# Three orders in a state-space layer: decay and B copy on ScalarE, B rows on TensorE, a normalisation on VectorE

### What does this kernel compute?

```python
def _L1_attn_ref(x, W_in, conv_w, conv_b, W_delta, b_delta, W_B, W_C, W_out, A_log, D):
    x_gate, x_in = jnp.split(x @ W_in, 2, axis=-1)
    x_in = jax.nn.silu(x_gate) * x_in
    ...                                      # causal convolution of 4 taps along time, per channel
    delta = jax.nn.softplus(x @ W_delta + b_delta)
    Bm = x @ W_B
    Cm = x @ W_C
    A = -jnp.exp(A_log)

    def step(h, inputs):
        d_t, b_t, c_t, xt = inputs
        dA = jnp.exp(d_t[..., None] * A)
        h = dA * h + (d_t * xt)[..., None] * b_t[:, None, :]
        y_t = jnp.einsum('bn,bdn->bd', c_t, h)
        return (h, y_t)
    ...                                      # scan over the 512 tokens, 16 states, 256 channels
    y = jnp.swapaxes(ys, 0, 1) + D * x_in
    return y @ W_out
```

### Which lines change?

Three orders are changed; no instruction is added or taken away. VectorE normalises the second batch before the first batch's rates. ScalarE makes the decay of a step first and then copies the B row of two steps later. TensorE spreads the B rows right behind the C row, ahead of the side work and the output product; the bound of that loop is one lower, so that a row keeps its place among the steps apart from the move.

```diff
@@ VectorE, before the steps
+            normalise(nc.vector, 1)
             dve.wait_ge(consts_ready, 4)
             rates(0)
             dve.wait_ge(xc_ready, HALVES)
             nc.vector.memset(decay[:, :, :, 0:1], 0.0).then_inc(zeros_ready, 1)
-            normalise(nc.vector, 1)
@@ ScalarE, in the steps
             for i in range(N_STEPS):
                 b, n = divmod(i, DS)
-                if i + COPY_LEAD < N_STEPS:
-                    copy_b(i + COPY_LEAD)
                 if n == 0:
                     act.wait_ge(rate_ready, b + 1)
                 if i >= 2:
                     act.wait_ge(state_ready, i - 1)
                 for half in range(HALVES):
                     last = nc.scalar.activation(decay[:, i % 2, half, 1:], rate[:, b % 2, half, 1:], ACT.Exp,
                                                 scale=a_neg[:, half, n:n + 1])
                 last.then_inc(decay_ready, 1)
+                if i + COPY_LEAD < N_STEPS:
+                    copy_b(i + COPY_LEAD)
@@ TensorE, in the steps
                 pe.wait_ge(seen_ready, i + 1)
                 if i + 1 < N_STEPS:
                     spread_c(i + 1)
+                while spread < min(i + B_LEAD, N_STEPS):
+                    spread_b(spread)
+                    spread += 1
                 if b + 1 < B:
                     for j in PE_SIDE.get(n, ()):
...
                 for half in range(HALVES):
                     last = mm(p_out[:], w_out[:, half, :], seen[:, i % 2, half, :], start=False,
                               stop=(n == DS - 1 and half == HALVES - 1))
                 last.then_inc(out_psum, 1)
-                while spread < min(i + B_LEAD + 1, N_STEPS):
-                    spread_b(spread)
-                    spread += 1
```

### What did one profiled run look like?

How to read it: one execution, slowest core, us unless ns; L and a number is a source line. 1 busy time by engine, 2 the same in 40 slices (tenths; PEclk the granted TensorE clock), 3 DMA queues, 4 the chain that set the end, 5 groups by cost and what they waited for, 6 DMA issues and landing times. The chain is left out here.

```text
span 799.3 us, 11177 instructions
## 1 busy us (share of the span) xinstructions
PE 597.7 (75%) x3709; PEld 375.5 (47%) x3709; DVE 554.8 (69%) x901; ACT 383.3 (48%) x722; POOL 354.3 (44%) x251
## 2 busy tenths in 40 slices
PE   2379999999975298828488888888876555888881
PEld 0136556555635298713133333333322254887770
DVE  7586687777705645445699999999999766454443
ACT  3035666656662043328377677578554112333332
POOL 6213050320000267732647757756775003777771
PEclk9998999999995589968599999999999855999996
DMA  3713031130002511220000000000000070111115
GB/s 91 239 45 118 3 122 39 56 108 2 3 1 85 215 37 49 47 64 0 0 0 1 0 0 1 0 0 1 0 1 0 20 270 16 47 46 46 46 46 169
DMA packets 34525, 40.69 MB, mean 51 GB/s; under 512 B 3888, under 2 KB 29808, under 8 KB 34352
## 3 DMA queue, kind: packets, MB, share of 16 engines
q1 hardware_dynamic: 29632, 30.74, 11.5%
q0 software_dynamic: 4608, 9.19, 4.3%
q10 hardware_dynamic: 240, 0.20, 0.1%
HBM read 20.12 MB, written 7.21 MB: 34 GB/s over the span
## 5 line engine op out<-in xcount | busy, mean ns | idle before, releaser
L1323 POOL TENSOR_TENSOR m_inflow<-m_dx,m_b_all 128x1024 f32<-128x1024 f32 x64 | 149.6, 2352 | 58.5 <-ACT m_b_all L1402 58.2
L1288 DVE TENSOR_TENSOR_SCAN m_state<-m_decay,m_inflow 128x1024 f32<-128x1024 f32 x64 | 145.8, 2280 | 10.4 <-ACT m_decay L1431 7.3
L987 POOL DMA_INDIRECT f_xs<-f_tokens,f_token x62 | 66.8, 1077 | 182.7 <-DVE f_token L868 164.4
L351 DVE TENSOR_REDUCE a_row_max<-a_mx 128x2 f32<-128x256 f32 (+3 forms) x128 | 102.3, 820 | 45.9 <-PE a_mx L636 45.5
L492 ACT ACTIVATE a_probs<-a_st 128x512 f32<-128x512 f32 x160 | 91.8, 596 | 69.9 <-PE a_st L608 67.9
L1539 PE MATMUL m_out<-m_seen,pack_later_f 128*128 128x512 f32 x256 | 123.6, 607 | 0.0
L1431 ACT ACTIVATE m_decay<-m_rate,m_a_neg 128x511 f32<-128x511 f32 x128 | 83.5, 689 | 3.4 <-DVE m_state L1288 3.4
L1001 POOL DMA_INDIRECT f_pair_y<-f_y,f_pair x62 | 68.4, 1103 | 30.9 <-ACT f_y L959 19.6
L898 DVE TENSOR_TENSOR f_hid<-f_sg,f_p_u 128x384 f32<-128x384 f32 x62 | 34.4, 554 | 68.6 <-PE f_p_u L1064 68.6
L634 PE MATMUL a_mx<-a_KA,a_QA 96*128 96x128 bf16 (+3 forms) x256 | 66.7, 314 | 16.2 <-DMA a_QA<-a_parts 12.1
L1277 DVE TENSOR_TENSOR m_seen<-m_state,m_c 128x1024 f32<-128x1024 f32 x64 | 76.7, 1198 | 0.7 <-PE m_c L1495 0.5
(11 more groups left out here) (209 smaller groups left out, 1055.0 us busy)
## 6 DMA issues: line engine op xcount, KB each, us to landing
f_w_all<-in_f_w SPq DMA_DIRECT2D x16, 576.0 KB, 7.5
a_QA<-a_parts SPq DMA_DIRECT2D x44, 128.0 KB
a_KA<-a_parts SPq DMA_DIRECT2D x44, 128.0 KB
f_back<-f_pair_y SPq DMA_DIRECT2D x12, 256.0 KB, 4.0
f_tokens<-f_xn SPq DMA_DIRECT2D x8, 256.0 KB, 2.3
pack_later_bf<-in_later_bf SPq DMA_DIRECT2D x1, 1056.0 KB, 7.5
x_sb<-in_x SPq DMA_DIRECT2D x4, 256.0 KB, 4.6
out<-x_sb SPq DMA_DIRECT2D x4, 256.0 KB, 2.4
```

The lines of the kernel that those rows point to most:

```text
L351: nc.vector.reduce_max(row_max[:, q % 2, r, 2 * p:2 * p + 2], mx[:, m % 2, :, 0:P * (r + 1)], AX_X).then_inc(mx_read, 1)
L987: nc.gpsimd.indirect_dma_start(xs[:, s % RING, :], None, tokens, bass.IndirectOffsetOnAxis(ap=token[:, s:s + 1], axis=0)).then_inc(xs_in[s ...
L1288: nc.vector.tensor_tensor_scan(state[:, i % 3, :, :].rearrange("p h t -> p (h t)"), decay[:, i % 2, :, :].rearrange("p h t -> p (h t)"), i ...
L1323: nc.gpsimd.tensor_tensor(inflow[:, k, :, :], dx[:, b % 2, :, :], b_all[:, k, :] .rearrange("p (o t) -> p o t", o=1) .broadcast_to([P, HAL ...
```

### How long did it take before?

| what | value |
|---|---|
| time, median of 3 runs | 803.37 us (799.28 to 804.53) |
| the profiled execution's own time | 801.14 us |
| its span in the profile | 799.3 us |
| TensorE matmul busy | 597.7 us (75%) |
| VectorE busy | 554.8 us (69%) |
| ScalarE busy | 383.3 us (48%) |
| GpSimd busy | 354.3 us (44%) |
| inflows on GpSimd (L1323), 64 | 149.6 us, mean 2352 ns |
| scans on VectorE (L1288), 64 | 145.8 us, mean 2280 ns |
| products with the C rows on VectorE (L1277), 64 | 76.7 us, mean 1198 ns |
| decays on ScalarE (L1431), 128 halves | 83.5 us, mean 689 ns |
| B copies on ScalarE (L1402), 64 | 37.3 us, mean 583 ns |

### Did it help?

The changed kernel takes 799.37 us (median of 9 runs, 795.78 to 800.42) against 802.04 us for the kernel before in its own 9 runs (799.28 to 804.53).

A forecast was written before the change was run, and what follows sets the result against it. The prediction took VectorE to set the pace in the state-space stage, so order returns only its gaps. Its terms, 4.5 + 1 + 1.7 - 0.9, about 6.3 us of 803.4, gave 797 us, range 790.5 to 802.

The forecast's parts named there:

- VectorE's wait of 7.3 us for the third scan's decay: Opening of the state-space stage: with the decay ahead of the B row copy, this 7.3 us wait goes.
- the 2.3 us by which the second batch's normalisation held the first scan: Opening: normalisation ahead of the rates falls into idle time, so the first scan starts 2.3 us sooner.
- TensorE at the slow clock: Opening: queued TensorE work, with the B/C projection ending about 395.6, leaves 4.5 of 9.6 us, perhaps 1 more.
- the decay behind each side softplus no longer waiting for a copy: Three batches: the decay behind the softplus skips a 0.57 us copy wait, 1.7 us saved in all.
- Side projections behind a B row: Three batches: side projections stand behind a B row and come 0.3 us later each, 0.9 us lost.
- order can give back only VectorE's gaps: State-space stage: VectorE sets the pace with hardly a gap, so reordering can win only its idle time.
- The way to the other side that the prediction named: Steps: late B rows block ScalarE's copies, holding every decay some 0.1 us more than is won; about 806 us.
- The forecast total of 6.3 us: Whole kernel: 4.5 + 1 + 1.7 - 0.9, about 6.3 us saved of 803.4.

### Why was the prediction right on the outcome and wrong on its middle terms?

The change made the kernel 0.43% faster (ratio 0.9957, interval 0.9937 to 0.9976), and the forecast was 0.8%, 797 us, within 1%. The main cause of the outcome: two orders won about 12 us in the state-space layer, and the third, TensorE's, gave about 8 us back. With TensorE's order alone undone the layer took 248.4 us against 260.7 before and 256.5 with the change, and the kernel 790.1 us, 1.5% less than before. TensorE's B rows now start right behind VectorE's product with the C row, so ScalarE's copy and GpSimd's inflow follow at a fixed time after it, and the inflow lies beside the split of the next batch's B and C on VectorE, whose instructions then do not end before it does. Six side instructions of that split, a cast and a subtraction (the third part) for each of three batches, grew from 5.3 to 12.1 us. With two inflows of each of these batches made to wait for the split, and nothing else touched, they fell to 3.2 us, the layer became 8.85 us shorter and the kernel took 787.66 us.

Point by point:

- VectorE's wait of 7.3 us for the third scan's decay, and the 2.3 us by which the second batch's normalisation held the first scan, were to go. Right: from the first gated product to the third scan the traces show 28.83 us before and 19.24 after, 9.6 us. With the normalisation alone put back, the third scan came 2.23 us later and the layer ended 2.65 us later.
- TensorE at the slow clock was to limit the next steps and leave 4.5 of these 9.6 us, or 5.5 with an earlier clock, its B/C projection ending at about 395.6 us of the trace. This step failed. The projection ended at 391.18. The granted clock from 380 to 400 us was 0.50 before, the lower of its two levels (1.2 GHz) throughout, and 0.84 after. In the changed kernel TensorE came to its products at 384.4 instead of 387.1 and went on with them, where before it had a single B row to do between 393.7 and 397.7; that this is what raised the clock was not tested apart. So 1.2 us more of waiting ahead of the split is all that this limit took. At the eighth scan 7.3 us were still won, although the split of this batch had already cost 1.2 us more (the third part 2.43 instead of 0.68 us, the cast 1.87 instead of 2.42).
- With the decay behind each side softplus no longer waiting for a copy, 0.57 us was to be saved in each of three batches. Right in kind, too small: the scans' three waits there fell from 3.1 to 0.3 us, because the softplus itself also ended about 0.5 us sooner against the scan before.
- Side projections behind a B row were to cost 0.3 us in each of three batches. Wrong: in the second and third of them VectorE's wait for the B/C projection was 1.02 us before and 0.80 to 0.81 after.
- The premise that order can give back only VectorE's gaps failed too: order also changed how long VectorE's instructions take. Missing altogether was what the moved row does to GpSimd's inflow, and through it to VectorE. In the second and third of the batches prepared as side work it cost 5.6 us: casts of 1.87 and third parts of 2.0 instead of 0.40 and 0.68 us. With the waits saved behind the softplus (2.8) and ahead of the split (0.4), and a new gap of 0.5 us, the 7.3 us at the eighth scan come down to 4.4 by this sum; 4.2 were measured at the end. The rows for it were there in the kernel before: the normalisation held for 7.09 us was the same thing at another place, and the first side cast, beside an inflow, had taken 2.42 us where the other two took 0.40. I treated the normalisation as a single event.
- The way to the other side that the prediction named, late B rows whose blocked copies hold the decays, does exist. With ScalarE's copy put back ahead of its decay, TensorE's order being kept, scans waited 19.6 us for decays and inflows, against 4.8 in the changed kernel, and the kernel took 814.71 us, 1.5% slower than before. The price of 806 us that the prediction put on it does not follow from its 0.1 us a step: 64 such steps on top of 803.4 us make about 810. In the change ScalarE's order shields the decays from it: no scan waited more than 0.1 us for one.

The forecast total of 6.3 us held two large errors of opposite sign: some 4 to 5 us given back at the slow clock, where 1.2 were, and nothing for the split, which grew by 6.8. That it came near the 4.2 us of the layer is chance: the errors nearly cancelled.

The Trainium skill, page "SBUF — State Buffer", section "Who interferes with whom", says that a VectorE cast in a two-port mode contends with GpSimd for a shared port pair, that a VectorE instruction with two SBUF inputs contends with a GpSimd instruction that reads SBUF, and that whoever issues first keeps the pair for the whole instruction. The traces agree with this in how long VectorE was held; which mode the cast ran in they do not show. The cast that started 0.76 us into an inflow ended 0.28 us after it and took 1.87 us instead of 0.40, and the third part, which reads two SBUF operands, took 2.03 instead of 0.68.

### What carries over to other kernels?

When an order moves the start of a producer, follow it to the last engine of the chain and ask which instruction will then run beside which, not only which wait ends sooner: a row that TensorE spread at another moment here came by way of ScalarE and GpSimd to VectorE, whose instructions became 6.8 us longer. If the instructions that get held are on the limiting engine and the holder is ahead of its need, make the holder wait: two waits on GpSimd in each of three batches took 8.85 us off the layer. And take a change of three orders apart: here TensorE's cost 8.1 us of the layer with the other two in place, and with ScalarE's undone the layer took 272.1 us, 11.4 more than before the change.

### What did the runs show of the hardware?

- A short VectorE cast, or a subtraction of two SBUF operands, that started during a GpSimd product did not slow down in proportion; it ended 0.28 us (cast) or 0.55 us (subtraction) after the GpSimd instruction, whether 0.4, 1.6 or 2.1 us were left of it when the cast started. The longer sum that makes the rates (128x1024) was held in the same way in both kernels: it ended 1.08 us after the inflow beside it and took 1.73 us, against 1.23 with GpSimd idle. The four-instruction normalisation took 1.11 us with GpSimd idle, and three of its four instructions 7.09 us beside GpSimd's products.
- The scan, whose decay lies in PSUM, and the product with the C row, which reads that row from PSUM, were not held: the scan at 455.98 took 2.28 us with an inflow starting inside it, the mean of all scans being 2282 ns.
